# Eight staging buffers for the first four groups, loads alone on GpSimd, and a new order of weight chunks and key blocks, in a causal attention kernel on eight cores

## What was changed

Until the last weight chunk, loads rotate through eight buffers: the three of before, the two of `xb`, and the tiles `av`, `hT` and `sq`, whose own use begins later; after it the three of before are used. The order of the loads is read from ORDER. GpSimd issues loads only; the stores of `yscr` and `out` are issued by SyncE, at the same places of ORDER, ahead of the key-block loads of that place. In groups 1 to 3 the 25 weight chunks stand between the entries of the tokens, and no longer behind them. An odd group walks through its key blocks as g-1, g, g-2, ..., 0, and no longer from g down. The epilogue has one more empty turn ahead of stage `w`, and the first tiles of tokens start one step of `A1` later.

```diff
@@ -26,6 +26,8 @@
 PTRING = 8
 LAG = 2
 XS = 3
+XSE = 8
+AV_SLOT, HT_SLOT, SQ_SLOT = 5, 6, 7
...
-ITEMS = []
-for _c in range(NCH):
-    ITEMS += [("wq", _c), ("wk", _c)]
-ITEMS += [("x", t) for t in range(12)]
-ITEMS += [("wv", c) for c in range(NCH)]
-ITEMS += [("x", t) for t in range(12, 16)]
-ITEMS += [("wf", c) for c in range(NCH)]
-ITEMS += [("x", t) for t in range(16, 20)]
-ITEMS += [("bw", c) for c in range(NCH)]
-ITEMS += [("lb", 0)]
-ITEMS += [("x", t) for t in range(20, 64)]
-NTH = {it: n for n, it in enumerate(ITEMS)}
...
 EPI = [[], ["h0"], ["h1"], ["h2"], ["h3"], ["ss"], ["a0"], ["a1"], ["v0"], [],
        ["x0", "a2"], ["n0", "a3"], ["r0", "v1"], ["m0"], ["x1", "t0"],
-       ["n1"], ["r1"], ["m1"], ["t1"], ["s"], ["gt"], [], ["w"], ["f0"],
+       ["n1"], ["r1"], ["m1"], ["t1"], ["s"], ["gt"], [], [], ["w"], ["f0"],
        ["f1", "u0"], [], ["o0", "f2"], ["f3", "u1"], [], ["o1"]]
...
 def kbs_of(g):
     kbs = list(range(g + 1))
-    return kbs[::-1] if g % 2 == 1 else kbs
+    if g % 2 == 0:
+        return kbs
+    kbs = kbs[::-1]
+    return [kbs[1], kbs[0]] + kbs[2:]
...
+def merge(a, b):
+
+    out, n, m = [], len(a), len(b)
+    for k in range(n + m):
+        if len(out) * n >= (n + m) * (n - len(a)) and a:
+            out.append(a.pop(0))
+        elif b:
+            out.append(b.pop(0))
+        else:
+            out.append(a.pop(0))
+    return out
+
+
 def prep_of(g):
-    nth = lambda k: [NTH[k, c] for c in range(NCH)]
+    nth = lambda k: [(k, c) for c in range(NCH)]
     sb = lambda *k: x_entries([4 * i + j for i in k for j in range(4)])
+    w = w_entries(nth("wv") + nth("wf") + nth("bw") + [("lb", 0)])
     if g == 0:
         return sb(1)
     if g == 1:
-        return sb(2) + w_entries(nth("wv"))
+        return merge(sb(2), w[:7])
     if g == 2:
-        return sb(3) + w_entries(nth("wf"))
+        return merge(sb(3), w[7:16])
     if g == 3:
-        return sb(4) + w_entries(nth("bw") + [NTH["lb", 0]])
+        return merge(sb(4), w[16:])
...
     out = []
-    for c in range(2 * NCH):
-        out.append(("pc", 0, c))
+    for c in range(NCH):
+        out += [("pc", "wq", c), ("pc", "wk", c)]
     out.append(("A0", 0, 0))
     xe = x_entries(list(range(4)))
     for k in range(8):
         out.append(("A1", 0, k))
-        if k < len(xe):
-            out.extend(xe[k])
+        if k:
+            out.extend(xe[k - 1])
...
+ITEMS = [item_of(tag) for tag in ORDER if tag[0] in ("pa", "pc", "ws")]
+NTH = {it: n for n, it in enumerate(ITEMS)}
+NEARLY = NTH["lb", 0] + 1
...
+def stage_slots():
+
+    slots, nth, after_, seen = [], [], {}, {}
+    for n in range(len(ITEMS)):
+        s = n % XSE if n < NEARLY else (n - NEARLY) % XS
+        if s in seen:
+            after_.setdefault(seen[s][-1], []).append(n)
+        nth.append(len(seen.setdefault(s, [])))
+        seen[s].append(n)
+        slots.append(s)
+    return slots, nth, after_, {s: len(v) for s, v in seen.items()}
+
...
         def xs_ap(n):
-            return xs[:, (n % XS) * D:(n % XS + 1) * D]
+            s = SLOT[n]
+            if s < XS:
+                return xs[:, s * D:(s + 1) * D]
+            if s < XS + XB:
+                return xb[:, (s - XS) * D:(s - XS + 1) * D]
+            if s == AV_SLOT:
+                return av[:]
+            return (hT if s == HT_SLOT else sq)[:].bitcast(F32)
...
+        def load(e, n):
+            kind, c = ITEMS[n]
+            if SLOT_NTH[n]:
+                e.wait_ge(xs_free[SLOT[n]], SLOT_NTH[n])
+            if kind == "lb":
+                e.dma_start(out=xs_ap(n)[0:NH, :],
+                            in_=dr["lb"]).then_inc(in_sem(n), 16)
+            else:
+                e.dma_start(out=xs_ap(n),
+                            in_=dr[SRCS[kind]][c]).then_inc(
+                                in_sem(n), 16)
...
             s = (2 * g + qb) % XB
@@ -548,6 +625,18 @@
                             out=kscr[sbk],
                             in_=ktile[:, sbk * NCH * KT:(sbk + 1) * NCH * KT],
                         ).then_inc(dir_out[sbk], 16)
+                    elif stage == "ys":
+                        e.wait_ge(y_done, 4 * (g + 1))
+                        o = (g % YR) * NCH * GQ
+                        e.dma_start(out=yscr[g],
+                                    in_=xh[:, o:o + NCH * GQ]).then_inc(
+                                        y_out[g % YR], 16)
+                    elif stage in ("o0", "o1"):
+                        qb = int(stage[1])
+                        e.wait_ge(out_rdy, 2 * (2 * g + qb + 1))
+                        e.dma_start(out=out[g, qb],
+                                    in_=xb_ap(g, qb)).then_inc(
+                                        out_done[(2 * g + qb) % XB], 16)
...
             def _(e):
-                srcs = {"wq": "wqt", "wk": "wkt", "wv": "wv", "wf": "wfc",
-                        "bw": "basewt", "x": "xkv"}
-
-                def load(n):
-                    if n >= len(ITEMS):
-                        return
-                    kind, c = ITEMS[n]
-                    if n >= XS:
-                        e.wait_ge(xs_free[n % XS], n // XS)
-                    if kind == "lb":
-                        e.dma_start(out=xs_ap(n)[0:NH, :],
-                                    in_=dr["lb"]).then_inc(xs_in[n % XS], 16)
-                    else:
-                        e.dma_start(out=xs_ap(n),
-                                    in_=dr[srcs[kind]][c]).then_inc(
-                                        xs_in[n % XS], 16)
-
-                for n in range(XS):
-                    load(n)
+                for n in range(XSE):
+                    load(e, n)
...
-                    if stage in ("pc", "wd"):
-                        load(ms + XS)
-                    elif stage == "pb":
-                        load(NTH["x", ms] + XS)
-                    elif stage == "xh":
+                    if stage in ("pb", "pc", "ws", "wd") and frees_item(tag):
+                        for k in LOADS_AFTER.get(NTH[item_of(tag)], ()):
+                            load(e, k)
+                    if stage == "xh":
...
-                    elif stage == "ys":
-                        e.wait_ge(y_done, 4 * (g + 1))
-                        o = (g % YR) * NCH * GQ
-                        e.dma_start(out=yscr[g],
-                                    in_=xh[:, o:o + NCH * GQ]).then_inc(
-                                        y_out[g % YR], 16)
                     elif stage == "yl":
                         e.wait_ge(y_out[g % YR], 16 * (g // YR + 1))
```

More of the change, by code:

```diff
@@ L34 @@
 NH = 113
-ITEMS = []
-for _c in range(NCH):
-    ITEMS += [("wq", _c), ("wk", _c)]
-ITEMS += [("x", t) for t in range(12)]
-ITEMS += [("wv", c) for c in range(NCH)]
-ITEMS += [("x", t) for t in range(12, 16)]
-ITEMS += [("wf", c) for c in range(NCH)]
-ITEMS += [("x", t) for t in range(16, 20)]
-ITEMS += [("bw", c) for c in range(NCH)]
-ITEMS += [("lb", 0)]
-ITEMS += [("x", t) for t in range(20, 64)]
-NTH = {it: n for n, it in enumerate(ITEMS)}
+SRCS = {"wq": "wqt", "wk": "wkt", "wv": "wv", "wf": "wfc", "bw": "basewt", "x": "xkv"}
 EPI = [[], ["h0"], ["h1"], ["h2"], ["h3"], ["ss"], ["a0"], ["a1"], ["v0"], [],
        ["x0", "a2"], ["n0", "a3"], ["r0", "v1"], ["m0"], ["x1", "t0"],
-       ["n1"], ["r1"], ["m1"], ["t1"], ["s"], ["gt"], [], ["w"], ["f0"],
+       ["n1"], ["r1"], ["m1"], ["t1"], ["s"], ["gt"], [], [], ["w"], ["f0"],
        ["f1", "u0"], [], ["o0", "f2"], ["f3", "u1"], [], ["o1"]]
@@ L94, in w_entries @@
         if k >= 1:
-            e.append(("wd", 0, items[k - 1]))
+            e.append(("wd",) + items[k - 1])
         if k < n:
-            e.append(("ws", 0, items[k]))
+            e.append(("ws",) + items[k])
         out.append(e)
     return out
+def merge(a, b):
[8 more added lines that the diff above has]
+    return out
 def prep_of(g):
-    nth = lambda k: [NTH[k, c] for c in range(NCH)]
+    nth = lambda k: [(k, c) for c in range(NCH)]
     sb = lambda *k: x_entries([4 * i + j for i in k for j in range(4)])
+    w = w_entries(nth("wv") + nth("wf") + nth("bw") + [("lb", 0)])
     if g == 0:
@@ L179, in schedule @@
                 out.extend(prep.pop(0))
-            if g and n == len(steps) // 2:
-                if g + 1 < NG:
-                    out.append(("xh", g + 1, 0))
+            if g and g + 1 < NG and n == len(steps) // 2:
+                out.append(("xh", g + 1, 0))
         while held:
@@ L188, in schedule @@
             out.extend(prep.pop(0))
+        if diag(g, m_all - 1):
+            out.append(("mk", g, m_all - 1))
         if g == 0:
             out.append(("xh", 1, 0))
-        if diag(g, m_all - 1):
-            out.append(("mk", g, m_all - 1))
         if g + 1 < NG:
@@ L217, with item_of @@
 ORDER = schedule()
+def item_of(tag):
+    if tag[0] in ("pa", "pb"):
+        return ("x", tag[2])
+    return (tag[1], tag[2])
+ITEMS = [item_of(tag) for tag in ORDER if tag[0] in ("pa", "pc", "ws")]
```

(118 more changed lines are left out.)

## What the kernel has to compute

```python
x = x + layernorm(attn(layernorm(x)))
x = x + layernorm(ffn(layernorm(x)))
# x: (4, 8192, 1024) float32; D = 1024

def attn(x):
    q, k, v = x @ Wq, x @ Wk, x @ Wv
    att = softmax(causal(q @ k.T / 32))
    return layer_norm(att @ v + v, gamma, beta) @ Wfc + bfc

def ffn(x):
    gate = softmax(x @ router_W.T + router_b)
    w = top2(gate) / (sum(top2(gate)) + 1e-6)
    h = einsum("bsi,eri->bser", x, routed_A)
    routed = sum_e(w[e] * (h[e] @ routed_B[e].T))
    return x @ base_W.T + base_b + (x @ shared_A.T) @ shared_B.T + routed
```

## Where the time went without the edit

| | before |
|---|---|
| time, median of 3 runs | 1734.38 us (1726.79 to 1738.06) |
| time of the profiled execution | 1734.17 us |
| its span on the slowest core | 1732.6 us (cores 1708.8 to 1732.6) |
| PE busy over the span | 1536.7 us (89%) |
| DVE, ACT busy | 786.2 us (45%), 724.4 us (42%) |
| PE busy in 433 to 866 us, at granted clock 0.99 | 413.35 of 433 us |
| PE busy in 866 to 1300 us, at granted clock 1.00 | 425.67 of 434 us |
| PE busy in 1300 to 1732 us, at granted clock 0.98 | 398.04 of 432 us |
| chain that ended last | PE 73%, DMA 8%, DVE 6%, ACT 5% |

### Profiler output for the unedited kernel

One profiled execution on the slowest core, in us unless ns is written; L12 is line 12 of the kernel. 1 busy time (PEld: TensorE's weight loads), 2 busy tenths in 40 slices (PEclk: granted clock), 3 DMA queues, 4 the chain that ended last, 5 costly groups with the idle time before them and its releaser, 6 DMA issues.

```text
span 1732.6 us, 39703 instructions; the slowest of 8 cores (1708.8 to 1732.6 us)
## 1 busy us (share of the span) xinstructions
PE 1536.7 (89%) x13316; PEld 1230.8 (71%) x13316; DVE 786.2 (45%) x1627; ACT 724.4 (42%) x1654; POOL 125.7 (7%) x226
## 2 busy tenths in 40 slices
PE   4765559798989999999999999999999999999984
PEld 1454447576867878778787787888788788778862
DVE  1543635553635454462626444435443533343343
ACT  2446465433434435343444443444344333333432
POOL 3111111000000000000010000010000000000000
PEclk9987889899999999999999999999999999999997
DMA  7565675845464558484683792695585177447610
GB/s 205 168 201 152 183 182 168 222 147 147 150 216 157 197 168 265 141 264 151 198 245 142 233 318 70 214 298 160 197 275 212 74 260 246 153 159 254 236 58 25
DMA packets 71778, 325.31 MB, mean 188 GB/s; under 512 B 9135, under 2 KB 9263, under 8 KB 49056
## 3 DMA queue, kind: packets, MB, share of 16 engines
q1 hardware_dynamic: 39168, 209.73, 37.0%
q0 software_dynamic: 32416, 113.03, 21.1%
HBM read 262.78 MB, written 58.20 MB: 185 GB/s over the span
## 4 chain that ended last, share of the span: by engine, by line
PE 73%; DMA 8%; DVE 6%; ACT 5%; issue 4%; DVEq 3%; ACTq 1%; POOL 0%; SPq 0%; POOLq 0%
PE psS L1306 22%; PE psO L1331 22%; PE psE L1468 6%; PE psE L1351 6%; PE psE L1408 6%; PE psE L1282 5%; DMA s_xs<-xkv 2%; DMA vscr<-s_xk 1%; PE psE L1255 1%; DMA s_xs<-wkt 1%; DMA s_xs<-wfc 1%; DVEq L1017 1%; DMA s_xs<-wqt 1%; PE psE L1479 1%; PE psE L1437 1%
## 5 line engine op out<-in xcount | busy, mean ns | idle before, releaser
L1306 PE MATMUL psS<-s_qp,s_ktile 128*128 128x256 bf16 (+1 forms) x4352 | 554.9, 272 | 37.2 <-ACT s_ptb L774 21.9
L1331 PE MATMUL psO<-s_ptb,s_vtile 128*128 128x256 bf16 (+1 forms) x4352 | 560.2, 273 | 24.8 <-DVE s_ptb L1007 18.4
L1306 PEld LDWEIGHTS psS<-s_qp,s_ktile 128*128 128x128 bf16 x4352 | 413.7, 99 | 117.6 <-issue 43.9
L1331 PEld LDWEIGHTS psO<-s_ptb,s_vtile 128*128 128x128 bf16 x4352 | 420.4, 99 | 80.9 <-issue 27.9
L774 ACT ACTIVATE s_ptb<-psS,s_cst 128x256 bf16<-128x256 f32 (+1 forms) x544 | 253.4, 468 | 345.5 <-PE psS L1306 325.2
L1027 DVE TENSOR_TENSOR s_acc<-s_acc,s_ptb 128x256 f32<-128x256 f32 (+1 forms) x528 | 220.3, 417 | 303.6 <-ACT s_ptb L774 258.2
L1071 DVE SCALAR_TENSOR_TENSOR s_av<-psE,s_sc_a,s_cbc 128x512 f32<-128x512 f32 x60 | 45.1, 752 | 161.7 <-PE psE L1408 161.3
L1468 PE MATMUL psE<-s_bw,s_xnT 128*128 128x512 bf16 x488 | 117.1, 383 | 1.5 <-ACT s_xnT L855 1.5
L1408 PE MATMUL psE<-s_wfc,s_hT 128*128 128x512 bf16 x480 | 113.4, 379 | 2.1 <-DVE s_cbc L959 2.1
L1351 PE MATMUL psE<-s_yb,s_wv 128*128 128x256 bf16 x960 | 114.6, 273 | 0.0
L1351 PEld LDWEIGHTS psE<-s_yb,s_wv 128*128 128x128 bf16 x960 | 93.8, 98 | 10.9
(11 more groups left out here) (183 smaller groups left out, 1250.4 us busy)
## 6 DMA issues: line engine op xcount, KB each, us to landing
s_ktile<-kscr SPq DMA_DIRECT2D x84, 1024.0 KB, 6.8
s_vtile<-vscr SPq DMA_DIRECT2D x84, 1024.0 KB, 10.0
s_xs<-xkv POOLq DMA_DIRECT2D x64, 512.0 KB, 6.6
s_xb<-xq POOLq DMA_DIRECT2D x32, 512.0 KB, 7.8
out<-s_xb POOLq DMA_DIRECT2D x32, 512.0 KB, 4.0
vscr<-s_xk SPq DMA_DIRECT2D x48, 256.0 KB, 8.7
kscr<-s_ks SPq DMA_DIRECT2D x48, 256.0 KB, 7.1
yscr<-s_xh POOLq DMA_DIRECT2D x15, 512.0 KB, 3.5
```

The lines of the kernel that those rows point to most:

```text
L1306: mm = e.matmul(out=bank_of(b)[:, lo:256], lhsT=ktile[:, ko:ko + 128], rhs=qp[:, qo + lo:qo + GQ], start=c == 0, stop=c == NCH - 1)
L1331: mm = e.matmul(out=psO[:, c * GQ + lo:(c + 1) * GQ], lhsT=vtile[:, vo:vo + 128], rhs=pt_ap(m, lo), start=ms == 0 and c % 2 == 0, stop=las ...
```

## A guess before measuring

TensorE was taken to bound the kernel from about 433 us on; before that, the order of the work. 1734 - 27 - 4 - 4 - 8 - 3 + 4 = 1692, with overlap 1696 us, range 1666 to 1720 us.

## Timing with the edit

Faster: a run takes 3.3% less time than it did.

The changed kernel takes 1675.66 us against 1731.45 us for the kernel before in the same comparison, a ratio of 0.967 (95% interval 0.9625 to 0.9716). The gain of 56 us lies inside the predicted range, but it is half as large again as the 38 us forecast. The profiled execution took 1676.04 us. In a few executions of any of these kernels one die runs at a lower clock (one of the changed kernel took 1914.37 us at 0.81 to 0.83); the ratios leave such executions out, and leaving them out of the medians as well would lower none of those given here for the changed kernel and its variants by more than 0.5 us.

What follows compares the result with a forecast made beforehand.

Steps and rivals of the forecast that it cites:

- The prologue gains 4 us: Prologue, moving 204 GB/s at a DMA share of 0.77: eight loads in flight take off 4 us.
- Chunks between the tokens and loads far ahead recover 27 us of idle TensorE time in groups 1 to 3: From 130 to 260 us: about half of 55.5 us idle TensorE time, 27 us, is recovered.
- the clock 4 us: Groups 1 to 3: a fuller TensorE should see a better granted clock, worth some 4 us.
- Loads that stand behind the stores on GpSimd cost 8 us: Between 300 and 480 us: stores leaving GpSimd take away stalls, 8 us at most.
- The newest block second gains 3 us: Starts of odd groups: the newest key block second hides the last tiles' latency, 3 us.
- SyncE, waiting in order for out and yscr, loads key blocks 4 us too late in all: Key-block loads: SyncE stands at stores ahead of them, an estimated loss of 4 us.
- the worst case: All fifteen groups: late key-block loads cost 4 us each, 60 us against a gain of 42, giving 1752 us.
- an allowance of 4 us for overlap: Whole kernel: overlap between the terms allowed for by forecasting 1696 us where the sum gave 1692.

## Afterwards

### Why the prediction was right on the whole and short in its parts

**The cause as measured.** (The times of single groups below are those of the matmul that sums the rows of the group's softmax, its row sums, and like the mean spans they are means over the eight cores of one profiled execution.) The gain of 56 us (1731.45 to 1675.66 us) has three main sources. The largest is the eight staging buffers: with three buffers, and the weight chunks behind the tokens, the kernel took 1710.55 us, and with eight 1689.58 us, 21 us less. Weight chunks between the tokens of groups 1 to 3 are worth 14 us more (1689.58 to 1675.66 us). One more empty turn ahead of stage `w`, which transposes the gate, is worth about 15 us: with this turn as the only change the mean span of the cores fell from 1723.2 to 1707.8 us, and without it the changed kernel took 1696.11 us, with a mean span 14.8 us longer than with it. Some 5 us are left for the stores, the block order and the later first tiles together. The direction and the range were right, but of the three main sources one was mis-sized and one left out, and two smaller terms were not borne out. That the total came near is in part luck.

**"The prologue gains 4 us": the step was mis-sized, it gained 13.8 us.** The forecast saw 204 GB/s at a DMA share of 0.77 and took off a tenth of the time. The same row allows more: the kernel before needed about 47 us for the first part of the weight product, and at a share of 0.78 some 10 of them are idle DMA time (an estimate, 0.22 x 47). The changed kernel does the same 64 matmuls in 38 us. Both rows, the kernel before first:

```profile
0.00:47.00 47.00, 21.79 (x64) 7.20 (x65) 8.04 (x16) 12.73 (x20) 14.76 (x30) 0.89 0.78 208
0.00:38.00 38.00, 18.47 (x64) 6.63 (x65) 7.94 (x16) 12.59 (x20) 17.91 (x35) 0.91 0.96 277
```

Length times share is 36.7 us before and 36.5 us after: the transfers cost the same, and what went is the time in which none ran. With three buffers a load could be issued only when a conversion had released its buffer. The waits of the kernel before until 48 us:

```profile
DVE s_wfc L916 <- DMA s_xs<-wkt: 36.1, 8, 7.6
...
PE psS L1216 <- DVEq L920: 25.2, 7, 10.0
ACT s_bw L673 <- DMA s_xs<-wqt: 24.6, 7, 7.0
POOL s_xs L591 <- DVE s_wfc L916: 14.5, 6, 6.2
```

and those of the changed kernel in the same stretch:

```profile
PE psS L1284 <- DVEq L984: 19.5, 7, 9.3
DVE s_wfc L980 <- DMA s_xs<-wkt: 12.4, 2, 6.8
...
DVE s_wfc L980 <- DMA s_xb<-wkt: 5.7, 2, 3.2
...
DVE s_wfc L980 <- DMA s_av<-wkt: 5.0, 2, 2.7
DVE s_wfc L980 <- DMA s_sq<-wkt: 4.7, 2, 2.4
```

VectorE's wait for the chunks of `wkt` fell from 36.1 to 27.8 us, over all buffers, and didn't go away: the first 43 us are bound by their loads at a share of 0.97, 283 GB/s, a rate 1.39 times that of before (283 / 204). Group 0 kept the lead and added to it, as its tokens had landed meanwhile: the chain of the kernel before holds two token loads between 54 and 83 us, 3.67 and 3.71 us long, and that of the changed kernel none in this part. In the two kernels that differ in the number of buffers alone, the row sums of group 0 came at 94.8 us with three and at 81.0 us with eight. The Trainium skill, "DMA: Bandwidth & Descriptors", section "Measured (HBM→SBUF, 128 partitions, SWDGE, issued from GpSimd)", gives about 358 GB/s to each core when both cores of a memory domain stream. The traces stay below it: 283 GB/s in these 43 us, with all eight cores loading, and 318 GB/s in the fastest of the 40 slices of the kernel before; no run here shows 358 GB/s over such a stretch.

**"Chunks between the tokens and loads far ahead recover 27 us of idle TensorE time in groups 1 to 3, and the clock 4 us": right in mechanism, 23 us in total.** From the row sums of group 0 to those of group 3 it took 171.6 us before and 148.6 us after. Of these 23 us the buffers alone bring some 7: with eight instead of three the lead grows from 13.8 us at group 0 to 20.9 us at group 3. The spread of the chunks brings 14.5 us: with it the row sums of group 3 came at 229.6 us and without it at 244.1 us. By group 2 it was 18 us (164.0 against 182.2 us), and group 3 gives 4 us back. The forecast treated the groups alike and didn't see that group 3 prepares the tile that group 4's queries are made of. Its tokens, which came first before, now share the group with nine chunks, and their last keys are stored late. The chain of the changed kernel shows it (start, length, what): the last chunk on ScalarE, the store of the keys, the load of the queries, and then TensorE's work on them.

```profile
210.81 1.15 ACT s_lb L783
212.40 1.23 ACTq L816
213.98 3.35 DMA kscr<-s_ks
217.37 0.49 issue
217.88 6.08 DMA s_xh<-kscr
224.19 3.57 PE psE L1350 x16
```

TensorE stands for 10.7 us in this wait, and with eight buffers and the chunks behind the tokens none of the eight cores has it between 150 and 300 us. Of the time still lost there, 13.8 us are TensorE's waits for the softmax on ScalarE (150 to 300 us), which handles chunks and softmax in one queue and is busy for 37.15 of 44 us in the stretch from 173 us; on other cores the wait for normalised tiles is of the same size (5.8 to 17.4 us). (A chunk's second pass there takes 1.15 us, where the forecast had 1.06 us for both.) That ScalarE's load is the limit is argued from these rows and wasn't tested. The clock can't be told apart from the rest: it was granted at 0.78, 0.84 and 0.90 in the three stretches from 130 us, and at 0.88, 0.96 and 0.88 after, while the work in them differs. The Trainium skill, "TensorE: Matmul & The Clock Gate", section "Part 1: The HAM clock gate", names 1.2 and 2.4 GHz as the two levels of the clock; by it the mean values here are mixtures of the two. The trace agrees where a stretch is cut short enough: 0.50 from 479.9 to 486.7 us in the kernel before, and 1.00 on either side of it.

**"Loads that stand behind the stores on GpSimd cost 8 us": this step failed.** GpSimd stood at those stores for 62.0 and 29.5 us, but that was time of an engine with slack. With the stores back on GpSimd and all else as changed, the kernel took 1678.49 us, and the row sums of groups 3, 6 and 9 came no later (229.6, 466.6 and 764.9 us against 229.6, 468.6 and 766.7). What the stores on SyncE are worth, 2.8 us in the medians and 3.9 us in the mean span, comes by another way: the tail behind the row sums of group 15 is 5.7 us longer with the stores on GpSimd (see the last section).

**"The newest block second gains 3 us": not borne out.** With the old order put back the kernel took 1677.83 us at the same ratio, 0.967, and no loss repeats at the starts of the odd groups, where the forecast placed the gain. A gain of 2 or 3 us in all can't be excluded.

**"SyncE, waiting in order for out and yscr, loads key blocks 4 us too late in all", or in the worst case 4 us in each group: neither happened.** SyncE did stand there (its waits in the changed kernel, 433 to 1610 us; the second is at `out`, the third at `yscr`):

```profile
SPq L654 <- PE psO L1399: 503.6, 69, 13.0
SPq L636 <- DVEq L1259: 185.1, 23, 22.2
SPq L629 <- DVE s_xh L1119: 179.9, 9, 34.4
```

The first is the release of a ring slot, its natural wait, and it was 752.8 us before: the time at stores came out of slack. TensorE shows no wait for a key block in that stretch. (The 1752 us of the worst case count these 4 us twice: 60 us in their place give 1748 us.)

**What was left out.** The prediction called TensorE the limit from 433 us on, at 413.35 of 433 us, and gave the additional empty turn no term. Yet 95% busy left 20 us in that one stretch. On the slowest core TensorE waited 11.9 us between 433 and 1610 us for the gate's VectorE chain, in twelve waits: one of 5.2 us, one of 2.8 us, and ten of 0.3 to 0.9 us. The turn moves stage `w` behind another step of attention. With it as the only change, this wait falls from 10.1 to 0.4 us in the mean of the eight cores, and the way from group 3 to group 15 from 1397.8 to 1383.1 us, 14.7 us less. The other 5 us weren't attributed. A part may be the clock: the longest wait ends in a stretch of half clock (a timeline row of the kernel before, with the idle time ahead of it in brackets, and the row of the stretch).

```profile
481.99 0.44 PE L1448 MATMUL psE<-s_identb,s_wh 128*113 128x128 bf16 x2 [5.20 <-DVE s_wh L1174]
```

```profile
479.90:486.70 6.80, 4.71 (x21) 3.06 (x22) 4.39 (x15) 2.27 (x7) 0.56 (x1) 0.50 1.04 255
```

In the kernel with the turn added, the half clock at this place lasts 3.4 us. The wait was in the trace of before, one line of waits away, and the turn is the second or third largest part of the gain: it and the spread of the chunks can't be ranked.

The total lies in the range because errors of both signs offset in part. The forecast had 8 us for stalls at stores that cost nothing where it saw them, 3 us for a block order with no gain that shows, and 8 us too many in groups 1 to 3. Against that stand 10 us too few in the prologue, 15 us for the turn, a feared 4 us that didn't come, an allowance of 4 us for overlap, and a tail 3 us shorter, which nobody forecast.

### What to carry to other kernels

In a load-bound prologue, ask how many loads can be in flight: with every buffer waiting for its release, DMA was idle for a fifth of 47 us, and deeper staging gave back 9 of them. When weight conversion shares an in-order engine with softmax, spread it over the steps, but keep whatever the next group needs first ahead of it. And in a stretch where TensorE is 95% busy, look at its own short waits: one stage that comes a little too early in every group was worth about as much as the spread of the chunks, 15 us against 14.

### What the runs showed of the hardware that was not expected

With stores on GpSimd the program ends later, and most of the difference is not the store but the DRAIN at its end, an instruction that every engine has at the end of its part of the program. In the changed kernel with its stores put back on GpSimd the timeline has, from the last VectorE operation of the slowest core on,

```profile
1669.15 0.75 DVE L1253 SCALAR_TENSOR_TENSOR s_xb<-psO,s_sc_a,s_xb 128x512 f32<-128x512 f32 x1
1670.60 0.54 POOL L720 DMA_DIRECT2D out<-s_xb  x1 [1.99 <-DVEq L1259]
```

with the span ending at 1677.9 us, 8.0 us after that operation; in the changed kernel the last two end at 1671.39 us

```profile
1669.76 1.63 DVE L1253 SCALAR_TENSOR_TENSOR s_xb<-psO,s_sc_a,s_xb 128x512 f32<-128x512 f32 x2 [0.90 <-ACT s_sc_a L961]
```

and the span at 1674.5 us, 3.1 us later. The view of the line on which the engines end the program tells where the 4.9 us lie (duration in ns, then the start). First with the stores on GpSimd:

```profile
L599 POOLq DRAIN  x1: 4066/4066/4066, 1673.6 to 1673.6; - x1
```

Then the changed kernel, GpSimd and SyncE:

```profile
L599 POOLq DRAIN  x1: 5007/5007/5007, 1618.1 to 1618.1; - x1
L599 SPq DRAIN  x1: 7/7/7, 1674.3 to 1674.3; - x1
```

The last store lands 3.6 us after VectorE's last operation when GpSimd issues it (start 1670.6 us, 2.9 us to landing) and 2.8 us after it when SyncE does (1671.6 us, 2.6 us). Then GpSimd's DRAIN takes 4.07 us, and SyncE's 7 ns. GpSimd has its DRAIN in the changed kernel too, 5.01 us long, but starts it at 1618.1 us, as soon as its last load is issued, and is through 51 us before the end. So some 4 of the 4.9 us are the DRAIN and 0.8 us the way to the landing. In the kernel before the DRAIN takes 3.33 us at the very end. What sets its length isn't shown. It is the one place where it mattered which engine issues a store.
